# Rounding the feed-forward's input inside the second attention, and summing the residual on TensorE

## The diff under test

Three parts. In the preparation the loads have three semaphores in place of one, so that each engine waits for those it needs, the folding of the gate's weights is ordered anew, and the second group's normalisation stands before it. In the second attention each sequence's part of the feed-forward's input (256 rows) is now rounded: VectorE takes the block maxima and masks the exponents, ScalarE cuts, and GpSimd scales, rounds and multiplies back; the feed-forward's own rounding of its input is gone, as is the attention's rounding of the first group. In the feed-forward GpSimd only multiplies by the attention's result; TensorE sums x and this product in the bank of the down product, with two products with the identity, and ScalarE copies the sum out.

```diff
-            sp.dma_start(cst[:], consts.rearrange("p (i n) -> p i n", n=P)).then_inc(S.w_in, 16)
+            sp.dma_start(cst[:], consts.rearrange("p (i n) -> p i n", n=P)).then_inc(S.cst_in, 16)
             for g in range(NG):
                 if g == 2:
-                    sp.wait_ge(S.w_in, 16 * N_LOADS)
+                    sp.wait_ge(S.mat_in, 16 * N_MORE)
...
+            dve.memset(S.ks[0][:], 1.0).then_inc(ks_set, 1)
             statistics(0)
             statistics(1)
             normalised(0)
+            dve.wait_ge(S.w_in, 16 * N_FIRST)
+            dve.tensor_scalar(gw[:], S.gw_sb[:], S.v("ln2_g"), None, ALU.mult).then_inc(gate_scaled, 1)
+            normalised(1)
             fold_gate()
-            for t in range(NG + 1):
+            statistics(2)
+            for t in range(1, NG + 1):
...
-            act.wait_ge(S.w_in, 16 * N_LOADS)
-            act.activation(lna[:, 0:1], S.v("log_a"), ACT.Exp, scale=-1.0).then_inc(exp_ready, 1)
+                act.dma_start(b2_in[i * E:(i + 1) * E, :], b2).then_inc(S.mat_in, 16)
             sa = Steps(act, steps_act)
             second_norm(0)
+            act.wait_ge(S.w_in, 16 * N_FIRST)
             turned(0)
+            act.activation(lna[:, 0:1], S.v("log_a"), ACT.Exp, scale=-1.0).then_inc(exp_ready, 1)
+            act.wait_ge(S.cst_in, 16)
...
-            pe.wait_ge(S.w_in, 16 * N_LOADS)
+            pe.wait_ge(S.cst_in, 16)
             turn_x(0)
+            pe.wait_ge(S.w_in, 16 * N_FIRST)
             pe.wait_ge(gate_scaled, 1)
             pe.matmul(p_gate[:, 0, :], S.more[:, MORE["centre_d"]:MORE["centre_d"] + P], gw[:], start=True, stop=True)
             pe.matmul(p_gate[:, 1, :], S.v("ln2_b").broadcast_to([P, P]), S.gw_sb[:], start=True, stop=True
...
+            qkv(0)
+            turn_x(1)
+            turn_h(1)
+            gate_columns(0)
+            for t in range(1, NG):
...
+            def source(c):
+
+                return S.y_all[:, 2 * c:2 * c + 2, :].rearrange("p n c -> p (n c)")
+
+            def scaled_input(c):
+
+                amax = amax_x[:, c, :]
+                pool.wait_ge(x_largest, c + 1)
+                sx.link(pool.tensor_scalar(amax, amax, 1.0 / 6.0, 1e-12, ALU.mult, ALU.max))
+                sx.link(pool.tensor_tensor(inv_x[:], amax, minus_one[:], ALU.pow))
+                sx.link(pool.tensor_scalar(inv_x[:], inv_x[:], 1.0 - 2.0 ** -24, None, ALU.mult))
+                pool.tensor_tensor(by_block(xw[:]), by_block(source(c)), bc_last(inv_x, NX, BLK), ALU.mult
+                                   ).then_inc(x_scaled, 1)
+
+            def rounded_input(c):
+
+                pool.wait_ge(x_cut, c + 1)
+                sx.link(pool.tensor_tensor(xm[:], xm[:], rounder[:].broadcast_to([P, 2 * D]), ALU.add))
+                sx.link(pool.tensor_tensor(xw[:], xw[:], xm[:], ALU.add))
+                sx.link(pool.tensor_tensor(xw[:], xw[:], xm[:], ALU.subtract))
+                sx.mark(fp4_value(pool, xw[:], NX, amax_x[:, c, :], source(c)))
+                sx.sync()
...
                 split(b, 1, left(b - 1, "start" if b == 1 else "middle", ("max", H - 3)))
                 if b > 1:
                     rows_ready(b - 2)
+                if layer == 1:
+                    scaled_input(b - 1)
 
                 pool.wait_ge(pr_free, b * STEPS + N_PR)
                 copy_v(b + 1, (b + 1) % 2)
                 split(b + 1, 0, left(b, "middle", ("max", HALF - 3)))
+                if layer == 1:
+                    rounded_input(b - 1)
             split(NB - 1, 1, left(NB - 2, "middle", ("max", H - 3)))
+            if layer == 1:
+                for c in range(NB - 2, NB):
+                    scaled_input(c)
+                    rounded_input(c)
...
-            def first_input():
-
-                sx = Steps(dve, steps_x)
-                x = S.y_all[:, 0:NT, :].rearrange("p n c -> p (n c)")
-                sx.link(fp4_largest(dve, x, NX, amax_x))
-                fp4_scale(dve, sx, NX, amax_x, inv_x)
-                sx.link(fp4_rounded(dve, sx, x, NX, xw[:], xm[:], inv_x))
-                fp4_value(dve, xw[:], NX, amax_x, x)
+            def largest_input(b):
+
+                x = S.y_all[:, bass.ds(2 * b, 2), :].rearrange("p n (k c) -> p (n k) c", c=BLK)
+                largest = amax_x[:].rearrange("p b k -> p (b k)")[:, bass.ds(b * NX, NX)]
+                dve.tensor_reduce(largest, x, AX.X, ALU.max, apply_absolute_value=True).then_inc(x_largest, 1)
+
+            def split_input(scaled):
+
+                dve.wait_ge(x_scaled, scaled)
+                fp4_exponent(dve, xw[:], xm[:]).then_inc(x_split, 1)
...
-                    if layer == 1 and kind == "last" and s == 4:
-                        first_input()
+                    if layer == 1 and s == (1 if kind == "last" else 5):
+                        largest_input(b)
+                    if layer == 1 and kind != "start" and s == 4:
+                        split_input(b)
...
+            else:
+                split_input(NB)
...
+                    if layer == 1 and kind != "start" and s == 6:
+                        cut_input(b)
+
+            def cut_input(split):
+
+                act.wait_ge(x_split, split)
+                fp4_excess(act, S, xm[:]).then_inc(x_cut, 1)
...
-            def output(g):
+            def scale_output(g):
 
                 z3 = z[g % 2][:].rearrange("p (n c) -> p n c", c=D)
                 pool.wait_ge(z_ready, g + 1)
-                pool.wait_ge(stored, g * 16 + 16)
-                pool.tensor_tensor(o[:], z3, S.s_all[:, now(g), :], ALU.mult).then_inc(z_scaled, 1)
-                pool.wait_ge(z_scaled, g + 1)
-                pool.tensor_tensor(o[:], o[:], S.x_all[:, now(g), :], ALU.add).then_inc(out_ready, 1)
+                pool.tensor_tensor(z3, z3, S.s_all[:, now(g), :], ALU.mult).then_inc(z_scaled, 1)
 
             def turn(g, first, last):
                 if g >= 2:
-                    output(g - 2)
+                    scale_output(g - 2)
                 if last:
                     return
                 pool.wait_ge(h_rounded, g + 1)
...
                 fp4_value(pool, hn[:], NH, amax_h[g % 2], hq[:]).then_inc(hq_ready, 1)
 
             turns(turn)
-            output(NG - 2)
+            scale_output(NG - 2)
...
-            def source(g):
-                return S.y_all[:, now(g), :].rearrange("p n c -> p (n c)")
-
-            def largest_input(g):
-                if g > 1:
-                    sx.sync()
-                sx.mark(fp4_largest(dve, source(g), NX, amax_x))
-
...
-            def round_input(g):
-
-                dve.wait_ge(x_cut, g)
-                sx.link(fp4_up(dve, xw[:], xm[:]))
-                sx.link(fp4_down(dve, xw[:], xm[:]))
-                sx.mark(fp4_value(dve, xw[:], NX, amax_x, source(g)))
-                sx.sync()
-                dve.sem_inc(xq_ready, 1)
-
             def turn(g, first, last):
-                ahead = g + 2 < NG
-                if ahead:
-                    largest_input(g + 2)
                 up(g, 1)
                 dve.wait_ge(up_free, 2 * g + 3)
                 if g >= 2:
                     dve.wait_ge(hq_ready, g - 1)
                 sh.mark(fp4_largest(dve, hv[:], NH, amax_h[g % 2]))
-                if ahead:
-                    scale_input(g + 2)
...
-                if ahead:
-                    round_input(g + 2)
...
                 act.wait_ge(z_done, g + 1)
                 if g >= 2:
-                    act.wait_ge(z_scaled, g - 1)
+                    act.wait_ge(summed, g - 1)
                 act.activation(z[g % 2][:], p_z[:], ACT.Silu).then_inc(z_ready, 1)
 
-            def cut_input(g):
-                act.wait_ge(x_split, g)
-                fp4_excess(act, S, xm[:]).then_inc(x_cut, 1)
+            def keep_output(g):
+                act.wait_ge(summed, g + 1)
+                act.wait_ge(stored, g * 16 + 16)
+                act.copy(o[:].rearrange("p n c -> p (n c)"), p_z[:]).then_inc(out_ready, 1)
 
             def cut_hidden(g):
                 act.wait_ge(h_split, g + 1)
...
                 if not last:
                     inputs(g + 1)
                     silu(g + 1, 0)
-                if g + 2 < NG:
-                    cut_input(g + 2)
                 if not first:
                     hidden(g - 1)
+                if g >= 2:
+                    keep_output(g - 2)
                 cut_hidden(g)
                 if not first:
                     output(g - 1)
 
             act.sem_inc(gate_ready, 1)
             inputs(0)
-            cut_input(1)
             silu(0, 0)
             turns(turn)
             hidden(NG - 1)
+            keep_output(NG - 2)
...
+            def add_input(g):
+
+                flat = lambda t: t.rearrange("p n c -> p (n c)")
+                pe.matmul(p_z[:], S.ident, flat(S.x_all[:, now(g), :]), start=True, stop=False)
+                pe.wait_ge(z_scaled, g + 1)
```

(124 more changed lines are left out.)

## What the kernel has to compute

```python
xn = _layernorm(x, axis=-1)
s = attention(xn)                         # 16 heads of 8, per sequence of 256
def fp4_quant_dequant(x):                 # blocks of 16 along the last dim
    xb = x.reshape(shape[:-1] + (shape[-1] // 16, 16))
    scale = jnp.maximum(jnp.max(jnp.abs(xb), -1, keepdims=True) / 6.0, 1e-12)
    xn = xb / scale
    return (_GRID[jnp.searchsorted(_MID, jnp.abs(xn))] * jnp.sign(xn) * scale).reshape(shape)
def fp4_linear(x, w):
    return jnp.einsum('bsk,nk->bsn', fp4_quant_dequant(x), fp4_quant_dequant(w))
h = jax.nn.silu(fp4_linear(xn, w_gate)) * fp4_linear(xn, w_up)     # 128 -> 352
g = jax.nn.silu(fp4_linear(h, w_down))                             # 352 -> 128
x = x + s * g
```

## The kernel as it stood

| | |
|---|---|
| time, median of 3 runs (lowest to highest) | 1002.33 us (997.04 to 1002.53) |
| the profiled execution's own time | 1001.17 us |
| its span in the profile | 999.4 us |
| mean granted TensorE clock | 0.883 |
| busy over the span: PE / DVE / ACT / POOL | 797.2 / 806.2 / 610.4 / 394.6 us |

### One profiled run, no edit

The page is one execution under the profiler, slowest core; times in us unless marked ns, Lnnn a source line. Parts: engine busy times, 40 slices in busy tenths (PEclk is TensorE's granted clock), DMA queues, the critical chain, the costliest instruction groups (busy, mean ns, idle before and its releaser), DMA issues. The chain is left out here.

```text
span 999.4 us, 23133 instructions
## 1 busy us (share of the span) xinstructions
PE 797.2 (80%) x6866; PEld 468.9 (47%) x6866; DVE 806.2 (81%) x1749; ACT 610.4 (61%) x1270; POOL 394.6 (39%) x684
## 2 busy tenths in 40 slices
PE   4878899999934999999992555579999999677675
PEld 3642333333314877887881333223333333356565
DVE  6768899999867555566745998889999997799983
ACT  3865677777715567676642778557777776334332
POOL 6852334444321777777851233221211120032331
PEclk9987999999965999999995766679999999787885
DMA  4692422222101544444422255522222220000001
GB/s 143 226 318 70 147 78 78 75 76 76 45 16 40 159 151 142 134 146 140 140 96 98 92 166 166 173 77 67 78 72 66 65 71 13 0 11 11 22 11 31
DMA packets 114717, 94.52 MB, mean 95 GB/s; under 512 B 10784, under 2 KB 102715, under 8 KB 114513
## 3 DMA queue, kind: packets, MB, share of 16 engines
q1 hardware_dynamic: 109104, 83.31, 26.9%
q0 software_dynamic: 4608, 8.93, 3.0%
q10 hardware_dynamic: 928, 1.32, 0.4%
HBM read 59.18 MB, written 34.08 MB: 93 GB/s over the span
## 5 line engine op out<-in xcount | busy, mean ns | idle before, releaser
L1186 ACT ACTIVATE pr<-score 128x512 f32<-128x512 f32 x512 | 279.2, 600 | 109.8 <-PE score L1254 109.5
L390 DVE TENSOR_REDUCE neg_max<-bank 128x2 f32<-128x512 f32 x480 | 303.2, 683 | 7.0 <-PE bank L374 6.0
L1254 PE MATMUL score<-qs,ks 51*128 51x256 bf16 x1024 | 179.3, 277 | 14.5 <-DVEq L1154 6.4
L374 PE MATMUL bank<-ks,qs 48*128 48x256 bf16 x960 | 168.5, 278 | 0.0
L1272 PE MATMUL p_o<-pr,vs 128*18 128x256 f32 x2048 | 163.9, 390 | 0.6 <-ACT pr L1186 0.6
L1254 PEld LDWEIGHTS score<-qs,ks 51*128 51x128 bf16 x1024 | 64.7, 95 | 156.4 <-issue 49.8
L399 POOL TENSOR_TENSOR max_parts<-neg_max,one 128x16 bf16<-128x16 f32 x64 | 14.2, 222 | 269.1 <-DVE neg_max L390 259.7
L1447 POOL DMA_INDIRECT y_all<-hn_scratch,token_i x72 | 76.7, 1065 | 50.8 <-DVEq L1520 29.1
L1453 POOL DMA_INDIRECT y_scratch<-y_all,to_i x72 | 77.3, 1073 | 28.9 <-issue 16.5
L1654 ACT ACTIVATE hid<-p_ha,b_slot 128x128 f32<-128x128 f32 x144 | 44.8, 363 | 66.2 <-PE p_hd L1765 66.2
L1776 PE MATMUL p_y<-w,hid 128*128 x576 | 83.4, 288 | 0.0
(11 more groups left out here) (324 smaller groups left out, 1626.6 us busy)
## 6 DMA issues: line engine op xcount, KB each, us to landing
w_now<-w_dram SPq DMA_DIRECT2D x72, 256.0 KB
ks<-k_scratch SPq DMA_DIRECT2D x128, 96.0 KB, 2.2
qs<-q_scratch SPq DMA_DIRECT2D x128, 96.0 KB, 2.3
k_scratch<-parts SPq DMA_DIRECT2D x16, 384.0 KB, 2.7
q_scratch<-parts SPq DMA_DIRECT2D x16, 384.0 KB, 2.9
k_scratch<-parts SPq DMA_DIRECT2D x16, 256.0 KB, 2.3
q_scratch<-parts SPq DMA_DIRECT2D x16, 256.0 KB, 3.0
both<-y_scratch SPq DMA_DIRECT2D x8, 512.0 KB, 4.0
```

Of the source, the lines that this page charges most:

```text
L374: return pe.matmul(bk[:, qt * L:(qt + 1) * L], S.qs[u][rows, place(h), qt * P:(qt + 1) * P], S.ks[u][rows, place(h), :], start=True, stop= ...
L390: return dve.tensor_reduce(S.neg_max[:, h // (H // 2), :, col:col + 1], bk[:].rearrange("p (q t) -> p q t", t=L), AX.X, ALU.max, negate=True)
L1186: act.activation(pr[s % N_PR][:, 2 * k:2 * k + 2, :], score[k][:], ACT.Exp, scale=SCALE).then_inc(exp_done, 1)
L1254: scored = pe.matmul(score[k][:, j, :], ks[u][rows, place(h), kt * P:(kt + 1) * P], qs[u][rows, place(h), :], start=True, stop=True)
```

## Timing with the edit

New time over old: 1.0108, so slower.

The kernel became slower: 1012.0 us, median of 10 runs (1011.2 to 1017.59), against 1002.65 us for the kernel before (median of 10). The ratio is 1.0108, 95% interval [1.0081, 1.0135]. The profiled execution took 1011.1 us, its span is 1009.2 us.

What follows compares the result with a forecast made beforehand. It took a VectorE, ScalarE and TensorE chain to bound the feed-forward and VectorE the second attention. Terms: -11 + 9 + 3 - 3 = -2 us, a little more from TensorE's clock: 998 us, range 985 to 1013 us.

Steps and rivals of the forecast that it cites:

- a clock that TensorE would hold: Whole kernel: TensorE, denser with work, might hold its clock, worth a little beyond the summed -2 us, giving 998 us.
- GpSimd's new steps fit in its idle time.: Second attention: GpSimd, busy 7.35 of 40 us, absorbs its new rounding steps, except behind the last sequence.
- strongest way to slower: Feed-forward turns stay at 16.5 us; GpSimd's rounding delays the maxima's split half a microsecond a sequence: 1014 us.
- VectorE is busy 39.70 of 40 us, so its two new steps lie on the path: Second attention: VectorE's two new steps cost about 0.6 us a sequence, 9 us over 15 sequences.
- The feed-forward, 11 us forecast: Second feed-forward: turns fall from 16.6 to 14.2 us; with the first turns 12 us gained, less 1 at the end.
- Behind the last sequence, 3 us forecast: End of second attention: GpSimd rounds two blocks, some five passes each at half of 1.37 us, costing perhaps 3 us.
- The opening, 3 us forecast: Kernel's opening: GpSimd's work starts earlier without the wait for all weights, gaining 2 to 3 us.

## Afterwards

### Why the prediction was wrong

The prediction was 998 us, no change within 1%: a gain of 11 us in the feed-forward, a cost in the second attention of 9 us on VectorE and of 3 us behind the last sequence, a gain of 3 us at the opening, and some 2 us for a clock that TensorE would hold. Measured were 1012.0 us, by the trace +27.6 us in the sequences of the attention, +4.9 us behind them, -22.6 us in the feed-forward and 0.0 before.

**The main cause** is GpSimd's order of work in the second attention. The four new rounding passes of each sequence can't start before ScalarE's cut, which the change places after step 6 of the steps 0 to 7; from the first pass to the split it is 3.00 us, and the split of the row maxima into bf16 parts, for which TensorE waits early in the next sequence, stands behind them. TensorE waited 18.1 us for it in 13 sequences, where the kernel before had no such wait, and a sequence grew from 11.8 to 13.4 us, in some to 14.4 at a granted clock of 0.88 (27.6 us over 15 sequences, 1.84 on average). With the cut moved two steps earlier and VectorE's mask one, and not an operation removed, the wait was 0 and the kernel took 983.8 us; with the passes left out of the sequences and the cut left late the wait was 0 too, and it took 988.9 us. In both the clock from 680 to 840 us was 1.00 again; every run with the wait shows 0.96 or 0.97 there. How the one leads to the other was not tried.

**"GpSimd's new steps fit in its idle time."** This is the step that failed. It set the engine's average idle time against the sum of the new work. GpSimd did its steps in the order of the program, and its idle time was no free room: 3.50 us of it sat ahead of the cut, and the work then fell just ahead of a split that others wait for. Replacing GpSimd's power of 2.93 us by a product of 0.22 us, which emptied the engine further, brought nothing (1014.3 us). The prediction's strongest way to slower did name this hold-up, at half a microsecond a sequence; it was 1.8. That its total of 1014 us lies near the measured time is luck: the other half of it, a feed-forward turn kept at 16.5 us, did not happen.

**"VectorE is busy 39.70 of 40 us, so its two new steps lie on the path", 9 us.** This failed too. The steps take 0.40 and 0.28 us, and lengthen the row by 0.53 us a sequence (0.33 and 0.20), and with the late split out of the way most sequences took 11.86 us, against 11.78 before the change: 1.2 us in the whole attention. VectorE's records before lay end to end, but in places they held room: ten maxima took 0.63 us each in one sequence and 0.60 in the next, where VectorE showed a wait of 0.34 us for TensorE instead. The Trainium skill, Perfetto Trace Analysis, section Identifying the Most-Contended Engine, holds occupancy to be a fair measure for VectorE of how near it is to its limit. Here it overstated it: at 39.70 of 40 us there was still room for nearly all of the 0.53 us.

**The feed-forward, 11 us forecast, 22.6 measured.** That the turn shortens once the rounding is gone was right; the size was off. A turn, from one maximum of the hidden block to the next, took 16.6 us before. It was forecast at 14.2 us, the 12.0 of a turn that has no input to round and 2.2 for TensorE's two new products, and took 12.83. The mis-sized term is the 2.2: the whole addition lengthened the turn by 0.8. The products took 0.86 and 0.87 us in place of 1.1 each, a price scaled from rows in which the clock was partly lowered, and they were added in full to a turn whose chain ran through VectorE and ScalarE alone, in which TensorE still idled, 1.64 us ahead of the down product alone. In the new kernel that chain runs through TensorE. The first two turns were priced low as well: beside four turns of 2.4 us the forecast leaves them some 2 us, and they gained 6.8 (14.64 us each before, 11.07 and 11.41 after). Of the 3.8 us that a later turn lost, 2.6 are the down product, 5.49 us at a granted clock of 0.50 and 2.92 at 1.00; the turn of 12.0 us, with 2.94, had this in it already. With the sum given back to GpSimd the feed-forward took 123.8 us, as with TensorE (123.9), and its middle turns kept the clock of 1.00, so the gain comes from the rounding that left and the move of the sum is neutral as far as these runs can tell.

**Behind the last sequence, 3 us forecast, 4.9 measured.** Two blocks and some five short passes each were forecast, and these were there; GpSimd's power was priced like a short pass and took 2.93 us. With a product in its place this stretch shrank from 10.61 to 7.87 us.

**The opening, 3 us forecast, nothing measured at the end.** The copy of the row maxima near the end of the first attention comes 1.1 us earlier in the trace (269.62 against 270.73 us), and at the start of the second attention both kernels stand at 651.5 us. Where that microsecond went was not tried; in the traces of the other runs, whose code up to there is the same, the second attention began between 651.9 and 655.0 us, so it can't be told from spread.

### What to carry to other kernels

When work moves to an engine with idle time, read its timeline, not its share: what does the new step wait for, and whose result stands behind it in the same queue? A step that waits for another engine should be placed so that its input comes before the next result that others need; moving two instructions by one and two steps was worth 28 us here. An engine whose records lie end to end may still have slack inside them, which the spacing of equal instructions shows. New work on an engine off the chain should be set against that engine's waits, at the places where they lie, before it is added to the time; and a product priced from rows at a lowered clock must be priced again for the clock that it will have, as the down product shows (5.49 us at 0.50, 2.92 at 1.00).

### What the runs showed of the hardware

A power of 128x16 on GpSimd took 2.93 us and one of 128x4 at the opening 1.02 us, where a product of 128x16 took 0.22 us. So the power's time grew with the columns, by about 0.16 us for each further one; this is an estimate from the two, whose exponents differ (-1 and -1/2).

VectorE's product of two tensors in local memory, 128x1408, took 1.62 to 1.63 us in the eight groups of the kernel after, with no instruction of GpSimd beside it. With the sum given back to GpSimd it took 2.72 to 2.73 us in the five groups in which GpSimd's addition of 1.26 us had started 0.01 to 0.02 us before it. The difference, 1.10 us, is nearly GpSimd's whole instruction. The Trainium skill, SBUF — State Buffer, says in its section Who interferes with whom that a VectorE instruction with two such inputs contends with a GpSimd instruction that reads there, and calls the port pair that they share an exclusive lock. The trace agrees with the first, and the length of the delay fits the second without proving it.
